# An eight-core macaron block: filler transposes on TensorE, and the prologue of its causal attention put in another order

**Profiler page.** How to read it: one execution, slowest core, us unless ns; L and a number is a source line. 1 busy time by engine, 2 the same in 40 slices (tenths; PEclk the granted TensorE clock), 3 DMA queues, 4 the chain that set the end, 5 groups by cost and what they waited for, 6 DMA issues and landing times. The chain is left out here.

```text
span 763.8 us, 15179 instructions; the slowest of 8 cores (753.4 to 763.8 us)
## 1 busy us (share of the span) xinstructions
PE 665.6 (87%) x5543; PEld 437.5 (57%) x5543; DVE 497.1 (65%) x1112; ACT 477.7 (63%) x1253; POOL 195.0 (26%) x142
## 2 busy tenths in 40 slices
PE   4898899989989889999897685999999996786785
PEld 1335688875543468888565554555555543374373
DVE  4787998564468888865567897687777402632633
ACT  2867789973467778998432354556566783663662
POOL 1696654000529344310000330000000001710700
PEclk9999999997999999999798888899999996896897
DMA  6502233350010123332001400000000000121210
GB/s 163 158 1 65 75 85 104 93 184 14 1 29 0 29 83 85 102 95 57 1 1 38 125 0 1 1 1 1 2 1 1 1 1 0 56 88 26 58 30 11
DMA packets 27306, 35.69 MB, mean 47 GB/s; under 512 B 8456, under 2 KB 15840, under 8 KB 26592
## 3 DMA queue, kind: packets, MB, share of 16 engines
q1 hardware_dynamic: 27232, 34.71, 16.0%
HBM read 14.58 MB, written 0.20 MB: 19 GB/s over the span
## 5 line engine op out<-in xcount | busy, mean ns | idle before, releaser
L1537 DVE TENSOR_REDUCE c_mparts<-c_ps 128x1 f32<-128x512 f32 (+2 forms) x192 | 118.8, 654 | 37.4 <-PE c_ps L1725 21.9
L1631 ACT ACTIVATE c_pr<-c_ps 128x768 f32<-128x768 f32 (+2 forms) x128 | 93.4, 770 | 55.6 <-PE c_ps L1740 47.5
L922 ACT ACTIVATE sS<-ps,mx 128x128 f32<-128x128 f32 x304 | 106.7, 377 | 32.9 <-DVE mx L600 32.8
L476 POOL TENSOR_TENSOR ta<-qk,rc 128x1024 f32<-128x1024 f32 x32 | 75.5, 2359 | 99.3 <-DVE tb L343 79.5
L600 DVE TENSOR_REDUCE mx<-ps 128x4 f32<-128x512 f32 x76 | 48.9, 685 | 66.0 <-PE ps L1083 66.0
L1725 PE MATMUL c_ps<-c_kT,c_qmT 128*128 128x512 f32 (+2 forms) x192 | 82.9, 463 | 5.8 <-DVE c_vv L1454 3.8
L1023 PE MATMUL ps<-wqkv,sS 128*128 128x512 f32 x152 | 78.5, 647 | 7.6 <-DVE qk L588 3.5
L1740 PE MATMUL c_ps<-c_qT,c_kT 128*128 128x384 f32 (+2 forms) x256 | 70.3, 360 | 2.7 <-ACT c_qT L1621 1.9
L922 ACT ACTIVATION_READ_ACCUMULATOR sS<-ps,mx 128x1 f32 x304 | 65.8, 216 | 0.0
L1725 PEld LDWEIGHTS c_ps<-c_kT,c_qmT 128*128 128x128 f32 x192 | 38.3, 204 | 44.2 <-DVE c_mparts L1537 36.7
L1101 PE MATMUL ps<-ident,sS 128*128 128x128 f32 x304 | 50.2, 290 | 13.5 <-ACT sS L922 9.3
(11 more groups left out here) (191 smaller groups left out, 1437.7 us busy)
## 6 DMA issues: line engine op xcount, KB each, us to landing
vs<-v SPq DMA_DIRECT2D x38, 256.0 KB, 2.3
ve<-v SPq DMA_DIRECT2D x76, 128.0 KB, 2.4
wqkv<-in_wqkv SPq DMA_DIRECT2D x4, 768.0 KB, 4.3
rc<-in_rope_cc SPq DMA_DIRECT2D x2, 1024.0 KB, 8.9
rs<-in_rope_s SPq DMA_DIRECT2D x2, 1024.0 KB, 12.2
w<-in_w SPq DMA_DIRECT2D x4, 341.0 KB
x_tok<-in_x SPq DMA_DIRECT2D x4, 256.0 KB, 6.9
ta<-in_local_mask SPq DMA_DIRECT2D x1, 1024.0 KB, 5.6
```

Source lines behind the costliest of these rows:

```text
L476: nc.gpsimd.tensor_tensor(by_head(ta[:, i % 2]), by_head(qk[:, i]), rc[:, i].rearrange("p z a d -> p z (a d)").rearrange("p z (o d) -> p z ...
L922: nc.scalar.activation(prob[:, p, s, :], ps[:, 2 + z, j * P:(j + 1) * P], ACT.Exp, bias=mx[:, p, s:s + 1], accum_out=rsum[:, p, s:s + 1]). ...
L1537: nc.vector.tensor_reduce(mparts[:, n % 2, HG * j + h, part:part + 1], ps[:, max_bank(unit), 0:width], AX_X, ALU.max).then_inc(S["c_max"], 1)
L1631: nc.scalar.activation(pr[:, step % 2, 2 * pair:2 * pair + 2, off:], ps[:, 2 * (unit % 2):2 * (unit % 2) + 2, off:QW], ACT.Exp, scale=floa ...
```

**Timings so far.**

| | us |
|---|---|
| median of 3 (lowest, highest) | 766.15 (763.62, 768.48) |
| profiled execution: its time | 765.59 |
| span of the slowest core, 6 | 763.8 |
| spans of the eight cores | 753.4 to 763.8 |
| TensorE matmul busy | 665.6 (87%) |
| VectorE, ScalarE, GpSimd busy | 497.1, 477.7, 195.0 |

**Task.**

```python
def layer(x, ...):                                   # 8 heads of 64, window 64
    q, k, v = split(shift_token(x) @ wqkv)           # 128 -> 3 * 512
    q, k = rotary_xpos(l2norm(q) * qs, l2norm(k) * ksc)
    x = x + local_attention(q, k, v) @ wo
    h = layernorm(shift_token(x)) * lg + lb
    a, g = split(h @ w1 + b1)                        # 128 -> 2 * 341
    return x + (a * gelu(g)) @ w2 + b2

def attn(x):                                         # causal, 16 heads of 8
    q, k, v = split(x @ W_attn + b_attn)
    q, k = rope(q), rope(k)
    return softmax(mask(q @ k.T / sqrt(8))) @ v @ W_proj + b_proj

# x: 1 x 2048 x 128, float32
x = x + 0.5 * ffn(_layernorm(x))                     # block 0
x = x + attn(_layernorm(x))                          # causal block
x = x + 0.5 * ffn(_layernorm(x))                     # block 1
```

**Change tried.** Six things are done. (1) Filler transposes of the identity into a bank that is not in use are put on TensorE wherever a stage begins or ends: in both layers of both FFN blocks, ahead of the first transposed queries (30), and in the causal block's last steps. (2) In block 0 each tile's squares are taken in two halves of 512 columns, the first as soon as the q half is projected. (3) The conversions of the mask and of the identity to bf16 go from ScalarE, between tiles 4 and 5, to GpSimd, ahead of its first rotation. (4) In the causal prologue the high parts and the values are written by ScalarE instead of VectorE, the value bias is added to the normalised output instead of to the values, each group has its own room, and the turns of keys and queries are spread between the units of the maxima. The exponential's table is loaded ahead of the key steps, and three more maxima are put in the first step. (5) In block 1 tile 0's norms are inverted ahead of tile 1's rotation, and its turned copies go ahead of the copies of v. (6) Block 1's layers begin with ten (layer 0 alone) and eight fillers.

```diff
+def keep_warm(nc, K, out, count):
+
+    for _ in range(count):
+        nc.tensor.transpose(out, K.ident[:, :], K.ident[:, :])
...
                 ln_apply(pool, nc.gpsimd, K, S, 1, LN_POOL, "ln_y_pool")
+                pool.wait_ge(S["ident_in"], 16)
+                pool.wait_ge(S["consts"], 48)
+                nc.gpsimd.tensor_copy(K.identb[:, :], K.ident[:, :]).then_inc(S["const_b"], 1)
+                nc.gpsimd.tensor_copy(mask[:, :, :], maskf[:, :, :]).then_inc(S["const_b"], 1)
...
                     for i in range(N):
                         rotate_raw(i, 0)
                         sum_squares(i, i % 2)
+                        if i == 0:
+                            invert_norms(0)
                         rotate_raw(i + 1, 1)
-                        if i < N - 1:
+                        if 0 < i < N - 1:
...
                 def square(i):
-                    act.wait_ge(S["qkv"], TILE_BASE[L] + i + 1)
                     past(act, S["sumsq"], TILE_BASE[L] + i - 1)
-                    nc.scalar.activation(sq[i % 2], ps[:, qk_bank(i):qk_bank(i) + 2].rearrange("p b n -> p (b n)"),
-                                         ACT.Square).then_inc(S["squares"], 1)
+                    for z in range(2):
+                        act.wait_ge(S["qkv" if z else "q_mm"], TILE_BASE[L] + i + 1)
+                        nc.scalar.activation(sq[i % 2][:, z * INNER:(z + 1) * INNER], ps[:, qk_bank(i) + z],
+                                             ACT.Square).then_inc(S["squares"], 1)
 
...
-                        if l == 0 and i == NGR:
-                            act.wait_ge(S["ident_in"], 16)
-                            act.wait_ge(S["consts"], 48)
-                            nc.scalar.copy(K.identb[:, :], K.ident[:, :]).then_inc(S["const_b"], 1)
-                            nc.scalar.copy(mask[:, :, :], maskf[:, :, :]).then_inc(S["const_b"], 1)
...
                         if i == 1:
+                            out_turned(0, 0, 1)
+                            out_turned(0, 0, 0)
                             out_v(0)
                             out_v(1)
...
-                if which == 1:
-                    out_turned(0, 0, 1)
-                    out_turned(0, 0, 0)
                 root_norms(N - 1)
...
                                               wqkv[:, INNER * z:INNER * (z + 1)], start=True, stop=True)
+                        if which == 0 and z == 0:
+                            mm.then_inc(S["q_mm"], 1)
                     mm.then_inc(S["qkv"], 1)
...
                 if l == 0:
+                    if which == 1:
+                        keep_warm(nc, K, ps[:, 5, 0:P], 10)
                     turn(L, 0)
                 elif which == 1:
                     pe.wait_ge(S["y_mlp"], TILE_BASE[L])
+                if which == 1:
+                    keep_warm(nc, K, ps[:, 5, 0:P], 8)
...
                     step(i)
+                    if which == 1 and i == 0:
+                        pe.wait_ge(S["v_out"], TILE_BASE[L] + 2)
+                        keep_warm(nc, K, ps[:, 7, 0:P], 14)
...
                 if NP == 1:
                     turn_o(N - 1)
                     output(N - 1)
+                    keep_warm(nc, K, ps[:, 5, 0:P], 5)
                     exchange(0)
+                    keep_warm(nc, K, ps[:, 5, 0:P], 16)
                     pe.wait_ge(S["w_mlp"], 208 * (L + 1))
                     turn_h(0)
                     turn_first()
+                    keep_warm(nc, K, ps[:, 5, 0:P], 10)
                 else:
+                    keep_warm(nc, K, ps[:, 5, 0:P], 6)
                     turn_h(0)
                     turn_o(N - 1)
                     turn_first()
+                    keep_warm(nc, K, ps[:, 5, 0:P], 4)
                     output(N - 1)
+                    keep_warm(nc, K, ps[:, 5, 0:P], 6)
                     exchange(1)
                     pe.wait_ge(S["w_mlp"], 208 * (L + 1))
                 for g in range(NGR):
...
-        new = done + max(rate, default=0)
+        new = done + max(rate, default=0) + (EARLY if s == 0 else 0)
...
-HIGH_BEFORE = {FIRST_TURN[0]: (0,), FIRST_TURN[0] + 2: (1,), FIRST_TURN[1]: (2,), FIRST_TURN[2]: (3,)}
+HIGH_BEFORE = {FIRST_TURN[0] + 2: (1,), FIRST_TURN[1]: (2,), FIRST_TURN[1] + 2: (3,)}
+LOW_AFTER = {3: 1, 8: 2, 14: 3}
...
 
             def biased(k):
 
-                g = GO[k]
                 dve.wait_ge(S["c_qkv"], k + 1)
-                past(dve, S["c_lo"], k if k >= 2 else 0)
                 b = 3 * (k % 2)
                 nc.vector.tensor_tensor(
-                    raw[:, k % 2, :, Q0[k]:], ps[:, b:b + 2].rearrange("p b (i n) -> p (b i) n", n=2 * C)[:, :, Q0[k]:],
+                    rotated(spare, k), ps[:, b:b + 2].rearrange("p b (i n) -> p (b i) n", n=2 * C)[:, :, Q0[k]:],
                     batt[:, Q0[k]:2 * C].rearrange("p (o n) -> p o n", o=1).broadcast_to((P, 4, 2 * C - Q0[k])),
                     ALU.add).then_inc(S["c_biased"], 1)
-                bv = batt[:, 2 * C:].rearrange("p (o h d) -> p o h d", o=1, d=D2)
-                nc.vector.tensor_tensor(
-                    vv[:, 4 * g:4 * g + 4, :, 0:D2], slots(ps[:, b + 2].rearrange("p (i n) -> p i n", n=C)),
-                    bv.broadcast_to((P, 4, H2, D2)), ALU.add).then_inc(S["c_v"], 1)
 
             def sine(k):
 
                 g = GO[k]
                 dve.wait_ge(S["c_biased"], k + 1)
-                past(dve, S["c_rot"], k)
+                dve.wait_ge(S["c_tp"], 3 + k // 2)
                 for a in range(2):
-                    halves = raw[:, k % 2, :, Q0[k]:2 * C].rearrange("p i (h a d) -> p i h a d", a=2, d=4)
+                    halves = rotated(spare, k).rearrange("p i (h a d) -> p i h a d", a=2, d=4)
                     nc.vector.tensor_tensor(
-                        cb[:, :, Q0[k]:].rearrange("p i (h a d) -> p i h a d", a=2, d=4)[:, :, :, a],
+                        sine_room(k).rearrange("p i (h a d) -> p i h a d", a=2, d=4)[:, :, :, a],
                         halves[:, :, :, 1 - a],
                         r2s[:, 4 * g:4 * g + 4, a].rearrange("p i (o d) -> p i o d", o=1
                                                              ).broadcast_to((P, 4, (2 * C - Q0[k]) // 8, 4)),
                         ALU.mult).then_inc(S["c_sin"], 1)
 
-            def parts(k):
+            def add_parts(k):
+
+                dve.wait_ge(S["c_cos"], k + 1)
+                dve.wait_ge(S["c_sin"], 2 * (k + 1))
+                nc.vector.tensor_tensor(rotated(spare, k), rotated(spare, k), sine_room(k),
+                                        ALU.add).then_inc(S["c_rot"], 1)
+
+            def low_parts(k):
 
                 g = GO[k]
-                dve.wait_ge(S["c_cos"], k + 1)
-                qk = raw[:, k % 2, :, Q0[k]:2 * C]
-                dve.wait_ge(S["c_sin"], 2 * (k + 1))
-                nc.vector.tensor_tensor(qk, qk, cb[:, :, Q0[k]:], ALU.add).then_inc(S["c_rot"], 1)
-                dve.wait_ge(S["c_rot"], k + 1)
-                if k:
-
-                    dve.wait_ge(S["c_ks"], 2 * k)
-                    dve.wait_ge(S["c_qs"], 2)
-                nc.vector.tensor_copy(hi[:, :, Q0[k]:], qk).then_inc(S["c_hi"], 1)
                 dve.wait_ge(S["c_hi"], k + 1)
                 for z, out in ((1, ks[:, 4 * g:4 * g + 4, :, 8:16]), (0, qs[:, :, :, 16:24])):
                     if z or k == 0:
-                        nc.vector.tensor_tensor(out, slots(raw[:, k % 2, :, z * C:(z + 1) * C]),
+                        nc.vector.tensor_tensor(out, slots(rotated(spare, k)[:, :, z * C - Q0[k]:(z + 1) * C - Q0[k]]),
                                                 slots(hi[:, :, z * C:(z + 1) * C].bitcast(F32)),
                                                 ALU.subtract).then_inc(S["c_lo"], 1)
 
...
+                    ALU.mult).then_inc(S["c_on"], 1)
+
+                dve.wait_ge(S["c_on"], n + 1)
+                part = o[:, :, 32 * g:32 * (g + 1)]
+                nc.vector.tensor_tensor(
+                    part, part, batt[:, 2 * C + 32 * g:2 * C + 32 * (g + 1)].rearrange("p (o n) -> p o n", o=1)
+                    .broadcast_to((P, OWN, 32)), ALU.add).then_inc(S["c_o"], 1)
...
             biased(0)
             dve.wait_ge(S["c_in"], 16 * 7)
             sine(0)
+            biased(1)
+            sine(1)
             nc.vector.tensor_copy(cmask[:, :, :], cmf[:, :, :]).then_inc(S["c_bias"], 1)
-            for k in range(1, 4):
-                biased(k)
-                if k == 3:
-                    for unit in range(MAX_BASE[1] // 8):
-                        unit_max(unit)
-                parts(k - 1)
-                sine(k)
-            for unit in range(MAX_BASE[1] // 8, MAX_BASE[1] // 4):
+            biased(2)
+            add_parts(0)
+            sine(2)
+            add_parts(1)
+            low_parts(0)
+            biased(3)
+            sine(3)
+            add_parts(2)
+            add_parts(3)
+            for unit in range(MAX_BASE[1]):
                 unit_max(unit)
```

(94 more changed lines are left out.)

**Outcome.** The edit saved 3.4% of the run time.

The changed kernel takes 739.74 us (median of 4) against 764.88 us for the kernel before (median of 4, the runs of both groups taken together). The ratio is 0.9661, with a 95% interval of 0.9602 to 0.9721: 25.1 us less by the medians. The profiled execution took 738.36 us, and its slowest core spans 736.6 us.

The account below looks back on a forecast made before the run. Limits: VectorE and ScalarE order in block 0, VectorE then TensorE in the causal prologue, TensorE's clock at stage changes. Gains of 8 + 8.5 + 9 + 0.5, about 26 us, discounted by a fifth, gave 745 us, range 733 to 756.

Parts of the forecast that it names:

- The sum and the discount: Whole kernel: gains of 8 + 8.5 + 9 + 0.5, about 26 us, cut by a fifth as several may end in the next wait.
- Block 0's order: Block 0's two layers: moving the mask's conversion saves about 2.5 us, halved squares most of the rest; about 8 us together.
- The causal block's order: Causal prologue: less VectorE work and spread turns save 7 us, with TensorE becoming the limit.
- The fillers of the causal block: Causal prologue: a warmer clock behind the 30 fillers, which fit in TensorE's wait of 3.65 us, gives 1.5 us.
- The fillers at the stage changes: Held clock: 1.5 to 2.5 us for each of four MLPs, about 1 us per layer's begin in block 1; 9 us together.
- stood idle just before: Stage changes: the reason given for TensorE's granted clock of 0.62 and 0.68, part of the time at 1.2 GHz.
- Tile 0's order in block 1: Block 1: gains under 1 us, since the value copies move behind it and hold the last projection.

**Why the prediction was right, and where its terms were off.**

**The main cause.** The kernel went from 764.9 to 739.7 us by two things of about the same size that add. The fillers hold TensorE at 2.4 GHz at most of the stage changes: put into the kernel before alone they took 14.3 us off (ratio 0.9813, interval 0.9748 to 0.9877), and taken out of the changed kernel they cost about 12 (749.96 and 753.31 us against 739.7). The new order of block 0 and of the causal block made the rest: with block 0's order put back the kernel took 745.8 us, with the causal block put back 744.3.

**The sum and the discount.** The prediction added 26 us and took off a fifth, because gains may end in the next wait, which gave 745 us. Measured were 25.1 us, so the sum was nearly right and the discount was not needed: the order alone and the fillers alone gave 12.4 and 14.3 us, 26.7 in all, and both together 25.9 by the ratio. That the sum came so near is in part luck, since two of its terms were off and in opposite directions: block 1's score steps gave 4.2 us that it had no term for, and a reorder of block 1 that was to gain cost 3.0.

**Block 0's order, predicted 8 us: held.** The prediction said that the mask's conversion stops ScalarE and so VectorE, and that squares in halves remove a wait of 0.62 us per two tiles. That wait fell to 0.19 us, the stall of 2.62 us went, and the two layers reach their first scores 5.1 and 2.2 us earlier. In the total, putting the order back cost 6.0 us by the medians and 7.4 by the ratios.

**The causal block's order, predicted 7 us: the size held, one reason was wrong.** Without fillers the prologue fell from 54.7 to 51.3 us and the key steps with the output from 171.1 to 167.9, 6.6 together. The prediction said that TensorE, with maxima and turns in one queue, would become the limit. That holds only for the first maxima, where VectorE waits 1.25 and 0.78 us for TensorE; the last 33 maxima run on VectorE back to back in 19.82 us. Nearly half of the gain came in the key steps, which the prediction did not price as an order effect. Which of the changes made it there was not tried. Its 0.61 us for each of 48 maxima is that of the 36 with 512 columns; of the other twelve, six took 0.51 and six 0.57.

**The fillers of the causal block, predicted 1.5 us: not far off, and not split.** The 30 ahead of the turned queries fill 3.44 us of the wait for the last maxima and leave 0.83 us of it. With all fillers the key steps and the output went from 167.9 to 166.8 us (1.1) in the new order and from 171.1 to 168.2 (2.9) in the old one. The 14 fillers in the last steps are in these figures too, and the 30 were not tried alone.

**The fillers at the stage changes, predicted 9 us: the mechanism held, the sizes did not stand where the prediction put them.** In block 1 the up-projection went from 6.95 to 4.48 us, where the prediction had 4.4. By the stages, the fillers gave 3.1 us in block 0 and 9.9 in block 1 (116.7 to 106.8) when put into the kernel before, and 2.8 and 6.3 in the new order. The 9.1 us of the second pair look like the predicted 9, but only because the reorder of block 1 took back 3.0 of what the fillers gave.

- Block 1: with the fillers put into the kernel before, its two MLPs gained 1.4 and 1.6 us, at the low end of the 1.5 to 2.5 that were predicted, and its layers' begins 1.2 and 1.4, where 1 was. The stretches from the first scores to the MLP gained 2.2 and 2.0 more, for which the prediction had no term.
- Block 0: 1.5 to 2.5 us for each MLP were read on the slowest core, and most cores do not have that loss. In the kernel before, the clock fell at the MLP on three of eight cores in each layer, and in the first layer it cost 0.8 to 1.9 us in the MLP itself (38.0 to 39.1 us against 37.2) and about 2 us on the way to it (112.4 to 112.7 us from the first scores, against 109.1 to 110.7); with the fillers it fell on none. The medians of the cores therefore show no gain in either MLP, and the 3.1 us of block 0 as a whole are no more than its scatter (411.5 to 418.7 us over the cores before, 411.2 to 415.6 with the fillers). The kernel's time is that of the slowest core, which had the dip in both layers, so the total can gain more than the medians show.

The prediction also gave a reason for the lower clock, that TensorE "stood idle just before". In block 1 there is such a wait, of 2.61 us, ahead of the MLP. In block 0 core 6 fell to 1.2 GHz with TensorE busy 8.30 of 10 us, and core 0 kept 2.4 GHz with the same waits and 8.07 of 10, so idle time alone does not tell where the clock falls. And it took the fillers for some 150; they are 192.

**Tile 0's order in block 1, predicted a gain of under 1 us: this step failed, in its sign.** With the fillers it loses 3.0: block 1 took 109.5 us with it and 106.5 with it put back, 107.4 with the copies alone put back. The prediction named the cost itself, that v's copies move behind the turned ones and hold the last projection, and took it as only eating the gain. The trace shows TensorE idle for 2.41 us at that place, and the first scores run at the lower clock behind it. Without fillers the same wait of 2.4 us stands there, and the first scores come 0.7 and 1.5 us later than in the kernel before, yet block 1 took 115.8 us against 116.7. That difference lies inside the scatter of the cores (115.1 to 118.3 and 116.4 to 118.0), so a gain without fillers is not shown either.

**What the clock alone would give.** Over a core's whole span the trace shows 88.4 us at a granted clock of 0.50 (1.2 GHz) in the kernel before, 38.4 with the fillers alone, 75.7 with the new order alone and 31.8 with both (means over the cores). The Trainium skill, "TensorE: Matmul & The Clock Gate", section "Terms", puts the penalty at the throttled time times the share of the clock that is withheld. By that rule, as an estimate, the 50.0 us less would be worth half, 25 us; 14.3 were measured. A likely reason, not tested, is that in part of that time the kernel waited for another engine and not for TensorE.

**What to carry to other kernels.**

Where the granted clock dips at stage changes, fillers that fit into waits can be worth a good part of what the slow time suggests, here 14.3 of an estimated 25 us; price the stages behind the gap as well, not only the first matmuls. Read such a dip on every core before pricing it: here it stood on all cores in block 1 and on three of eight in each MLP of block 0. Take each reorder apart where its own stage can be read: the one in block 1 made a wait of 2.4 us with and without the fillers, but only once the clock was held did its cost of 3.0 us stand clear of the scatter. Compare stages core by core in the traces where the totals scatter by more than the effect.

**What the runs showed of the hardware that was not expected.**

**The clock falls without a long idle time.** In the kernel before, core 6 was granted 0.62 between 365 and 375 us, although TensorE was busy 8.30 of the 10 us; the longest waits that end between 363 and 372 us are 0.88 and 0.78. Core 6 at that place:

```profile
365.01 1.57 PE L1217 MATMUL ps<-ident,qk 128*128 128x128 f32 x4 [0.78 <-DVE qk L734]
...
370.66 0.63 PE L1160 MATMUL ps<-st,shifts 128*128 128x48 f32 x2 [0.88 <-issue]
...
372.78 6.07 PE L1265 MATMUL ps<-qk,w 128*128 128x512 f32 x8
```

Core 0 of the same execution, which had the same waits and was busy 8.07 us between 365 and 375, kept 1.00:

```profile
364.68 1.57 PE L1217 MATMUL ps<-ident,qk 128*128 128x128 f32 x4 [0.78 <-DVE qk L734]
...
369.40 0.39 PE L1160 MATMUL ps<-st,shifts 128*128 128x48 f32 x2 [0.88 <-issue]
...
370.51 3.68 PE L1265 MATMUL ps<-qk,w 128*128 128x512 f32 x8
```

The waits alone do not tell on which core the clock falls; what does was not found. Sixteen fillers among these small matmuls went with 1.00 on all eight cores, in both layers of block 0, in the changed kernel and in the one with the fillers alone. The Trainium skill, "TensorE: Matmul & The Clock Gate", section "Part 1: The HAM clock gate (the "warmup" mystery)", says that the throttled state is the default and activity releases it; the trace agrees in so far as the slow time went from 88.4 to 38.4 us a core when work was added.

**A granted clock of 0.81, between the two levels.** In some executions the trace shows it in the last 110 us, on two neighbouring cores of a die at a time: cores 2 and 3 of the changed kernel, 0 and 1 of the one with the fillers alone and of the one with block 1's turned copies put back, 4 and 5 of the kernel before. It is no mean of 2.4 and 1.2 GHz: on core 1 with the fillers alone each stretch of 10 us between 650 and 680 us reads 0.81. Windows of core 1 in the kernel with the fillers alone, and of core 2 in the same execution:

```profile
645.00:680.00 35.00, 31.27 (x331) 24.20 (x330) 17.12 (x48) 22.57 (x75) 14.33 (x15) 0.81 0.26 78
700.00:730.00 30.00, 26.99 (x296) 19.64 (x294) 15.57 (x35) 21.25 (x74) 12.07 (x12) 0.81 0.19 54
```

```profile
640.00:680.00 40.00, 34.15 (x346) 23.77 (x344) 21.88 (x57) 25.28 (x79) 18.37 (x20) 0.96 0.25 68
700.00:730.00 30.00, 24.24 (x315) 19.13 (x316) 14.15 (x33) 21.46 (x72) 11.31 (x11) 1.00 0.20 54
```

Block 1 took 111.6 us on the two cores and 106.5 to 107.1 on the six others, so they set that run's time (750.5 us of span against at most 746.2). What brings this clock on was not tried. The other execution of that kernel that counts took 747.02 us instead of 752.33, with a mean clock of 0.971 to 0.977 on all eight cores.
